# Rows of integers transposed by a DMA instead of by TensorE, in an attention-convolution and quantised-FFN kernel

**Profile.** The page is one execution under the profiler, slowest core; times in us unless marked ns, Lnnn a source line. Parts: engine busy times, 40 slices in busy tenths (PEclk is TensorE's granted clock), DMA queues, the critical chain, the costliest instruction groups (busy, mean ns, idle before and its releaser), DMA issues.

```text
span 203.1 us, 3734 instructions
## 1 busy us (share of the span) xinstructions
PE 178.0 (88%) x877; PEld 105.6 (52%) x892; DVE 169.1 (83%) x370; ACT 156.4 (77%) x330; POOL 148.6 (73%) x148
## 2 busy tenths in 40 slices
PE   1995675899599999999999999999999999994773
PEld 2843421536265656565556556555555656571362
DVE  0068999599998988998999899989898989997762
ACT  4548868699989797889798979898987767658551
POOL 0579988689689898989898989898989695222000
PEclk9999998899999999999999999999999999999589
DMA  5899535010006010611060106010101010000001
GB/s 166 259 419 389 163 104 181 9 46 26 27 10 202 30 49 26 208 29 52 27 207 26 52 26 207 26 52 26 53 27 55 26 52 3 26 0 27 0 27 55
DMA packets 11536, 17.23 MB, mean 85 GB/s; under 512 B 1408, under 2 KB 7936, under 8 KB 11008
## 3 DMA queue, kind: packets, MB, share of 16 engines
q1 hardware_dynamic: 11520, 17.05, 25.2%
HBM read 14.95 MB, written 2.10 MB: 84 GB/s over the span
## 4 chain that ended last, share of the span: by engine, by line
PE 41%; POOL 19%; issue 17%; DVE 7%; ACT 7%; DMA 5%; SPq 2%; POOLq 0%; ACTq 0%; DVEq 0%
POOL kv L341 9%; DMA w_raw<-in_vw 5%; PE y_a L879 5%; PE o_bank L957 5%; PE y_b L879 5%; POOL sum L354 4%; PE v_bank L938 3%; PE g_bank L938 3%; PE mix_bank L913 3%; PE y_a L877 3%; PE y_c L879 3%; POOL x_all L368 3%; POOL rstd L334 2%; DVE w_clip L743 2%; DVE bias_rep L752 2%
## 5 line engine op out<-in xcount | busy, mean ns | idle before, releaser
L341 POOL TENSOR_TENSOR kv<-vT,ct_all 128x1024 f32<-128x1024 f32 x32 | 69.9, 2184 | 1.9 <-ACT vT L457 1.9
L354 POOL TENSOR_TENSOR sum<-prod 128x512 f32<-128x512 f32 x29 | 36.9, 1273 | 12.4 <-DVE prod L616 12.3
L438 ACT ACTIVATE silu_g<-g_bank,scales 128x512 f32<-128x512 f32 x31 | 21.2, 683 | 13.7 <-PE v_bank L938 13.7
L334 POOL TENSOR_TENSOR rstd<-ve,minus_half 128x1 f32<-128x1 f32 x32 | 17.6, 551 | 14.9 <-DVE ve L646 13.5
L879 PE MATMUL y_a<-kv,toep 128*128 128x512 f32 x48 | 25.1, 604 | 2.3 <-DVE prod L616 2.2
L879 PE MATMUL y_b<-kv,toep 128*128 128x512 f32 x48 | 25.7, 617 | 0.9 <-DVE prod L616 0.9
L680 DVE TENSOR_SCALAR v_bank<-bias_rep,inv_x 128x512 f32<-128x512 f32 x31 | 23.4, 754 | 1.2 <-DVE hid L687 0.2
L687 DVE TENSOR_TENSOR hid<-v_bank,silu_g 128x512 f32<-128x512 f32 x31 | 21.2, 683 | 3.6 <-ACT silu_g L438 3.5
L451 ACT ACTIVATE g_bank<-bias_rep,inv_x 128x512 f32<-128x512 f32 x31 | 21.2, 685 | 0.7 <-ACT silu_g L438 0.2
L938 PE MATMUL v_bank<-w_t,xqT 128*128 128x512 bf16 x62 | 19.2, 392 | 0.7 <-DVE v_bank L680 0.7
L938 PE MATMUL g_bank<-w_t,xqT 128*128 128x512 bf16 x47 | 15.7, 390 | 4.4 <-ACT xqT L530 2.8
(11 more groups left out here) (97 smaller groups left out, 376.2 us busy)
## 6 DMA issues: line engine op xcount, KB each, us to landing
x_all<-in_x SPq DMA_DIRECT2D x8, 256.0 KB, 3.0
toep<-in_toep SPq DMA_DIRECT2D x16, 128.0 KB, 2.1
ct_all<-in_ct SPq DMA_DIRECT2D x8, 256.0 KB, 3.3
c_all<-in_c SPq DMA_DIRECT2D x8, 256.0 KB, 3.7
xt<-in_xt SPq DMA_DIRECT2D x16, 128.0 KB, 2.2
out<-res SPq DMA_DIRECT2D x16, 128.0 KB, 1.8
w_raw<-in_gw SPq DMA_DIRECT2D x1, 1024.0 KB, 8.0
w_raw<-in_vw SPq DMA_DIRECT2D x1, 1024.0 KB, 10.2
```

The lines of the kernel that those rows point to most:

```text
L334: pool.tensor_tensor(out, var, minus_half[:, :], ALU.pow).then_inc(done, 1)
L341: pool.tensor_tensor(o.rearrange("p (i b j) -> p i b j", i=NH, j=NH), vT[:, u, half * P:(half + 1) * P].rearrange("p (b i) -> p i b", i=NH ...
L354: pool.tensor_tensor(sum4[:, u, half * UNIT:(half + 1) * UNIT], src[:, 0:UNIT], src[:, UNIT:], ALU.add).then_inc(sum4_done, 1)
L438: act.activation(silu_g[:, half * UNIT:(half + 1) * UNIT], bank_[:, :], ACT.Silu, scale=scales[:, u, 0:1]).then_inc(silu_done, 1)
```

**Timings so far.**

- time, median of 3 runs: 206.05 us (205.73 to 207.53)
- profiled execution: 205.32 us, span 203.1 us
- TensorE matmul busy: 178.0 us (88% of the span)
- VectorE busy: 169.1 us (83%)
- ScalarE busy: 156.4 us (77%)
- GpSimd busy: 148.6 us (73%)
- mean granted TensorE clock: 0.975
- DMA queue: 25.2% of 16 engines' span, 17.05 MB

**Reference program.**

```python
def bit_linear(x, w, b):
    scale_x = 127.0 / clip(max(abs(x), axis=-1), 1e-05)
    x_dq = clip(round(x * scale_x), -128.0, 127.0) / scale_x
    gamma_w = clip(mean(abs(w)), 1e-05)
    w_dq = clip(round(w / gamma_w), -1.0, 1.0) * gamma_w
    return einsum('bsd,hd->bsh', x_dq, w_dq) + b

def xattn(v, k, bias, x1, x2):
    kv = v[:, :, :, None, :] * x2[:, :, None, :, :]
    y = causal_convolution(kv, k) + kv * bias
    return einsum('bhijl,bhil->bhjl', y, x1)

x = x + xattn(layernorm(x), k, skip, ctx, ctx)
z = layernorm(x)
hidden = silu(bit_linear(z, gate_w, gate_b)) * bit_linear(z, val_w, val_b)   # 1024 wide
x = x + bit_linear(hidden, out_w, out_b)
```

**Change tried.** For tiles 0 to 12 ScalarE reads the low halves of `hq` in SBUF, subtracts the offset and writes bfloat16 integers to `hqi` (128 x 1024, in the memory of `w_abs`, 256 KB). SyncE then issues a transposing DMA from `hqi` to `hqT`, and the projection waits for it. Tiles 13 to 15 keep the transposes by TensorE and the copy from PSUM. `hqT` gets a third axis; SyncE's steps are all written out instead of looped.

```diff
--- before.py
+++ after.py
@@ -93,7 +93,7 @@
         silu_g = sb("silu_g", [P, HIDDEN])
         hid = sb("hid", [P, 2, HIDDEN])
         hq = sb("hq", [P, HIDDEN])
-        hqT = sb("hqT", [P, HIDDEN], bf16)
+        hqT = sb("hqT", [P, HCH, P], bf16)
         mean1 = sb("mean1", [P, 1])
         var1 = sb("var1", [P, 1])
         ve1 = sb("ve1", [P, 1])
@@ -121,6 +121,7 @@
         w_round = sb("w_round", [P, 2, 2 * HIDDEN])
         w_clip = sb("w_clip", [P, 2, 2 * HIDDEN])
         w_abs = sb("w_abs", [P, 2 * HIDDEN], bf16)
+        hqi = w_abs[:, 0:HIDDEN]
         w_t = sb("w_t", [P, 3, 2 * HIDDEN], bf16)
         w_sums = sb("w_sums", [P, 3])
         gam = sb("gam", [P, 3])
@@ -149,6 +150,7 @@
         oi16 = o_bank[:, :].bitcast(i16)
         xq16 = xq[:, :, :].rearrange("p u l -> p (u l)").bitcast(bf16)
         hq16 = hq[:, :].bitcast(bf16)
+        hqi16 = hq[:, :].bitcast(i16)
 
 
 
@@ -221,6 +223,8 @@
         hq_ready = sem("hq_ready")
         hqT_in_psum = sem("hqT_in_psum")
         hqT_ready = sem("hqT_ready")
+        hqi_ready = sem("hqi_ready")
+        hqT_in = sem("hqT_in")
         out_in_psum = sem("out_in_psum")
         res_ready = sem("res_ready")
 
@@ -279,6 +283,12 @@
 
             def load_xt(t, u):
                 sp.dma_start(xt[:, u, :], row(xt_d, t)).then_inc(xt_in[u], 16)
+
+            def transpose_hidden(t):
+
+                sp.wait_ge(hqi_ready, t + 1)
+                wait(sp, out_in_psum, t)
+                sp.dma_start_transpose(hqT[:, :, :], hqi).then_inc(hqT_in, 16)
 
             def store(t, u):
                 sp.wait_ge(res_ready, t + 1)
@@ -310,6 +320,8 @@
                 if active(t) and active(t + 1):
                     wait(sp, mix_in_psum, t)
                     load_xt(t + 1, 1 - u)
+                if active(t - 3):
+                    transpose_hidden(t - 3)
                 if active(t) and active(t + 2):
                     sp.wait_ge(y_ready, 4 * (t + 1))
                     load_toep(t + 2, u)
@@ -317,7 +329,9 @@
                 for t in range(TILES - 4, TILES):
                     store(t, t % 2)
 
-            pipeline(sp, step, drain)
+            for t in range(FIRST, TILES):
+                step(t, t % 2, t // 2, lambda tile: 0 <= tile < TILES)
+            drain()
             for u in range(2):
                 sp.wait_ge(stored[u], 16 * (TILES // 2))
 
@@ -458,15 +472,26 @@
 
             def quantise_hidden(t, u, n):
                 act.wait_ge(quant_ready, t + 1)
-                wait(act, hqT_in_psum, t)
+                if isinstance(t, int) and t > TILES - 3:
+                    act.wait_ge(hqT_in_psum, t - (TILES - 3))
+                else:
+                    wait(act, hqi_ready, t)
                 act.activation(hq[:, 0:n], hid[:, u, 0:n], ACT.Copy, bias=ROUND_BITS,
                                scale=quant_h[:, :]).then_inc(hq_ready, 1)
 
+            def hidden_integers(t):
+
+                act.wait_ge(hq_ready, t + 1)
+                wait(act, hqT_in, 16 * t)
+                act.activation(hqi, hqi16[:, 0:2 * HIDDEN:2], ACT.Copy,
+                               bias=-float(OFFSET)).then_inc(hqi_ready, 1)
+
             def evacuate_hqT(t, n, bank16=oi16):
-                act.wait_ge(hqT_in_psum, t + 1)
-                wait(act, out_in_psum, t)
-                act.activation(hqT[:, 0:n], bank16[:, 0:n], ACT.Copy, bias=-float(OFFSET))\
-                   .then_inc(hqT_ready, 1)
+                act.wait_ge(hqT_in_psum, t - (TILES - 3) + 1)
+                act.wait_ge(out_in_psum, t)
+                act.activation(hqT[:, 0:n // P, :],
+                               bank16[:, 0:n].rearrange("p (c r) -> p c r", r=P), ACT.Copy,
+                               bias=-float(OFFSET)).then_inc(hqT_ready, 1)
 
             def centre1(t):
 
@@ -550,7 +575,7 @@
                 if active(t - 1):
                     centre2(t - 1, 1 - u)
                 if active(t - 3):
-                    evacuate_hqT(t - 3, HIDDEN)
+                    hidden_integers(t - 3)
                 if active(t - 2):
                     silu(t - 2, u, 1, g_bank)
                 if active(t + 3):
@@ -830,12 +855,14 @@
                 quant_hidden(t, u)
 
                 dve.wait_ge(quant_ready, t + 1)
-                dve.wait_ge(hqT_in_psum, t)
+                dve.wait_ge(hqT_in_psum, 2)
                 dve.tensor_scalar(hq[:, UNIT:], hid[:, u, UNIT:], quant_h[:, :], ROUND_BITS,
                                   ALU.mult, ALU.add).then_inc(last_hq_ready, 1)
                 result(t - 1, 1 - u, (t - 1) // 2, o_bank)
                 dve.wait_ge(last_hqT_in_psum, 1)
-                dve.tensor_scalar(hqT[:, UNIT:], last_hqTi16[:, UNIT:], -float(OFFSET), None,
+                dve.tensor_scalar(hqT[:, HCH // 2:, :],
+                                  last_hqTi16[:, UNIT:].rearrange("p (c r) -> p c r", r=P),
+                                  -float(OFFSET), None,
                                   ALU.add).then_inc(last_hqT_ready, 1)
                 result(t, u, t // 2, last_out_bank)
 
@@ -949,18 +976,22 @@
             def transpose_hq(t, bank16=o16):
                 pe.wait_ge(hq_ready, t + 1)
                 if bank16 is o16:
-                    wait(pe, res_ready, t)
+                    pe.wait_ge(res_ready, t)
                 transpose_chunks(bank16, range(HCH)).then_inc(hqT_in_psum, 1)
 
             def project_chunks(bank_, chunks):
                 for c in chunks:
-                    mm = pe.matmul(bank_[:, 0:L], hqT[:, c * P:(c + 1) * P],
+                    mm = pe.matmul(bank_[:, 0:L], hqT[:, c, :],
                                    w_t[:, 2, c * L:(c + 1) * L],
                                    start=(c == 0), stop=(c == HCH - 1))
                 return mm
 
             def project(t):
-                pe.wait_ge(hqT_ready, t + 1)
+                if isinstance(t, int) and t > TILES - 4:
+                    pe.wait_ge(hqT_ready, t - (TILES - 4))
+                else:
+                    pe.wait_ge(hqT_in, 16 * t + 16)
+                    wait(pe, res_ready, t)
                 project_chunks(o_bank, range(HCH)).then_inc(out_in_psum, 1)
 
             def step(t, u, g, active):
@@ -995,8 +1026,6 @@
                     mix(t - 1, 1 - u, g + u - 1)
                 if active(t) and not at(t, 0):
                     conv(t, u, g, 2)
-                if active(t - 3):
-                    transpose_hq(t - 3)
                 if active(t - 2):
                     gate_val(t - 2, u, 1)
                 if active(t):
@@ -1029,7 +1058,7 @@
                 pe.wait_ge(last_hq_ready, 1)
                 pe.wait_ge(x2_ready, t + 1)
                 transpose_chunks(last_hqT16, range(HCH // 2, HCH)).then_inc(last_hqT_in_psum, 1)
-                pe.wait_ge(hqT_ready, t + 1)
+                pe.wait_ge(hqT_ready, 3)
                 project_chunks(last_out_bank, range(0, HCH // 2))
                 pe.wait_ge(last_hqT_ready, 1)
                 project_chunks(last_out_bank, range(HCH // 2, HCH)).then_inc(out_in_psum, 1)
```

**Forecast.** TensorE was taken to set the pace before, and a one-tile cycle through the transfer after: 9.3 us plus a 4.1 us trip is 13.4 us, 3.1 more per tile over 13 tiles, 206 + 40 = 246 us, range 224 to 285.

**After the run.**

| | before | after |
|---|---|---|
| time, median | 205.89 us (204.54 to 207.53, 4 runs) | 227.96 us (227.88 to 228.63, 4 runs) |
| profiled execution and its span | 205.32 us, 203.1 us | 227.93 us, 226.1 us |
| TensorE, share of the span | 88% | 79% |
| mean period from projection to projection, tiles 1 to 12 (11 periods) | 10.13 us | 11.71 us |

Medians are over all runs of a kernel; where some of them fell into a slower group, ratios and their intervals leave that group out.

A forecast was written before the change was run, and what follows sets the result against it.

The forecast's parts named there:

- Slower, because the cycle closes through the transfer: One tile's cycle, projection to next projection: TensorE stands until the transfer lands, new period about 9.3 us plus transfer; chance 0.96.
- The trip at 4.1 us: Transposing transfer between integer pass and projection: put above plain 256 KB transfers of 3.0 to 3.7 us, at 4.1 us.
- The rest of the cycle at 9.3 us: From projection start to the end of ScalarE's integer pass: 9.32 us, read from one tile's timeline before the change.
- The old period at 10.34 us: Projection to next projection before the change: every tile between warm-up and drain costs 10.34 us (117.18 to 127.52).
- its map from trip to time: Whole kernel: transfer of 2.4 us would give 224 us, 4.1 us gives 246 us, 7 us about 285 us.
- 13 full periods: Tiles on the new path: each of 13 adds 3.1 us, about 40 us in all; the drain stays.
- Half a microsecond per tile to be won at TensorE if the transfer were free, 200 us: Strongest faster case: transfer fits the free 1.5 us or ScalarE's pass starts earlier, 0.45 us won per period; chance 0.02.

**Why the prediction was right, and which terms it had wrong.**

The kernel became slower, 228.0 us instead of 205.9 us, as predicted. The main cause is the round trip of the transposing transfer, 3.1 us from issue to landing, inside a cycle that every tile has to close before the next. The rest of the cycle takes 8.6 us, and the period became 11.7 us where it had been 10.1 us. With the pass and the 13 transfers left in place but nothing waiting for them to land (the projection multiplied other values), the kernel took 206.5 us instead of 228.0 us. With the trip at 2.3 us (a plain transfer) the period was 10.9 us, with it at 2.4 us (half the bytes) 11.05 us.

**Slower, because the cycle closes through the transfer: right.** The prediction named the cycle, projection, `xq` transposes, gate matmuls, silu, quantising, integer pass (the pass of ScalarE that writes the integers for the DMA), transfer, projection, and said that TensorE, which runs in order, would stand at the projection. It stood 1.8 to 2.0 us per tile after a first wait of 3.26 us, 26.1 us in all. The Trainium skill ("DMA: Bandwidth & Descriptors", section "Rules for kernel authors") advises to issue a DMA early, compute, and wait on it late, so that its fixed cost is hidden. The trace agrees from the other side: here TensorE came to the wait 1.1 us after the pass had ended, with a trip of 3.1 us, and the rest was not hidden.

**The trip at 4.1 us: the step that failed.** It measured 3.1 us (3.1 to 3.2 in 13 transfers). The estimate started from plain transfers out of HBM, 3.0 to 3.7 us for 256 KB, and added 0.4 us to the longest for transposing. The base was wrong: a plain transfer of these bytes from SBUF to SBUF took 2.3 us. The surcharge for transposing was there, and larger, 0.8 us. The Trainium skill ("Advanced Engine Details and Errata", section "X-Bar Transpose (TRN2)") calls transposing DMAs as fast as regular ones; by that rule the trip would have been 2.3 us and the time 214.6 us. Here the measurement differs, 3.1 us against 2.3 us at 256 KB, and it decides.

**The rest of the cycle at 9.3 us: too long by 0.7 us.** It measured 8.6 us. Half of the error is the choice of the period: silu was 3.36 us behind the projection in the one that was read, but 2.96 to 2.98 us in eight of the twelve periods before the change, and 2.97 to 2.98 us in most of those after it. The other half was a wait in the old kernel: the pass started 3.35 us after quantising, with 0.31 us of ScalarE waiting for VectorE's `x` in between, and 2.96 us after it in the kernel after, without that wait. That VectorE was ahead there because TensorE's standing still had given it time is likely, and was not tested.

**The old period at 10.34 us: one period, and a long one.** The mean of the eleven periods was 10.13 us. This error, 0.2 us, worked against the first two. How far the three carried the forecast off shows in its map from trip to time: with 3.1 us for the trip it gives 233 us, and for a trip of 2.4 us it gave 224 us, where the kernel with half the bytes, whose trip was 2.4 us, took 216.4 us. That the result lies inside the range is owed to the width of the range as well.

**13 full periods: one too many, and other terms left out.** The prediction let each of 13 tiles add one full gain of the period. There are 12 periods from the first to the thirteenth projection. Start to first projection gained 1.5 us. With measured terms the sum is 12 x (11.71 - 10.13) = 19.0 us, plus 1.5 us, plus 2.8 us for the slow clock after the first wait, minus 0.3 us at the end: 23.0 us, the difference of the spans.

**The clock was not in the sum.** TensorE ran at 1.2 GHz for five microseconds after its first wait for a transfer, 2.8 us in all. In the later periods, with waits of 1.8 to 2.0 us, the granted clock stayed at 1.00. With the transfer made twice the waits were 4.9 to 5.2 us, nearly all of them were followed by some five microseconds near 1.2 GHz, and the period was 16.95 us instead of the 14.9 us that the second trip alone would give.

**Half a microsecond per tile to be won at TensorE if the transfer were free, 200 us: not there.** The prediction took it from TensorE's queue, which had no gap (99% busy from 66 to 166 us), that TensorE set the pace. It did not set it alone: with the wait for the transfer away and the transposes gone, the mean period was 10.12 us and the time 206.5 us, no better than before. A cycle through VectorE (range, hidden product, last convolution product) and GpSimd (sum, two outer products, reciprocal root) takes 10.2 us in both kernels and holds no TensorE work; taking half a microsecond per tile from VectorE's maximum, which lies outside this cycle, left the period at 10.1 us as well. That this cycle is what holds the period is read from the timelines. So the way to a faster kernel that the prediction named was not there: even a transfer that nobody waits for ended at no change.

**What to carry to other kernels.**

Before moving work off an engine into a transfer, look for the cycle from this tile's use back to the next tile's: if the transfer sits inside it, the new period is the rest of the cycle plus the trip, whatever the engines' busy shares say. Take the trip from a transfer between the same memories. A queue without a gap is no proof that relieving its engine helps; look for a second cycle of the same length that avoids it.

**What the runs showed of the hardware.**

- A transposing DMA of 256 KB of bfloat16 within SBUF landed 3.1 us after its issue (3.1 to 3.2 in the 13 transfers of the kernel after), one of 128 KB after 2.4 us, a plain one of 256 KB after 2.3 us. Its issuing instruction occupied SyncE's queue for 1.23 us (1.19 us at half the bytes), the plain one's for 0.47 us.
- Waits of TensorE of 1.8 to 2.0 us left the granted clock at 1.00 (2.4 GHz); in the run with two transfers, waits of 4.9 to 5.2 us were followed by a granted clock of 0.50 to 0.57 over the next five microseconds, from the third projection on. Between them it went both ways: after a wait of 2.73 us ahead of the first projection the projection took 1.05 us in the run where nothing waits for the transfer, 1.48 us with half the bytes, and 1.89 us with the plain transfer.
